# GpSimd's five whole-tensor operations on the attention keys, issued as one piece per token tile

**Profiler page.** One profiled execution on the slowest core, in us unless ns is written; L12 is line 12 of the kernel. 1 busy time (PEld: TensorE's weight loads), 2 busy tenths in 40 slices (PEclk: granted clock), 3 DMA queues, 4 the chain that ended last, 5 costly groups with the idle time before them and its releaser, 6 DMA issues.

```text
span 490.4 us, 8758 instructions
## 1 busy us (share of the span) xinstructions
PE 394.3 (80%) x2696; PEld 268.9 (55%) x2696; DVE 351.4 (72%) x521; ACT 293.4 (60%) x476; POOL 196.2 (40%) x346
## 2 busy tenths in 40 slices
PE   1679999697999947258778888888888676999995
PEld 1557778686878847123434444444444375755553
DVE  4787674547773377599989999999999647554443
ACT  3534431641323326188979989889989944287770
POOL 0755641303530011574434344333334360068882
PEclk9989999987999997655555555555555568899998
DMA  8811000000000019569999999999999910075522
GB/s 291 335 43 43 2 1 1 0 1 0 1 1 1 1 31 214 89 117 172 192 167 188 192 183 193 191 183 195 184 184 189 183 32 2 5 255 175 171 88 86
DMA packets 146552, 56.18 MB, mean 115 GB/s; under 512 B 134992, under 2 KB 143056, under 8 KB 145888
## 3 DMA queue, kind: packets, MB, share of 16 engines
q1 hardware_dynamic: 146528, 55.87, 52.0%
HBM read 21.19 MB, written 1.11 MB: 45 GB/s over the span
## 4 chain that ended last, share of the span: by engine, by line
PE 45%; DVE 20%; DMA 15%; issue 11%; ACT 5%; POOL 2%; SPq 1%; DVEq 0%; POOLq 0%; ACTq 0%
DMA pT<-pu 13%; PE psum L1125 7%; DVE smax L1009 7%; PE psum L1126 6%; PE psum L1127 6%; PE psum L1174 5%; PE psum L1391 4%; PE psum L1414 3%; PE psum L1288 3%; PE psum L1392 3%; PE psum L1145 3%; ACT pu L724 3%; DVE pl L794 2%; PE psum L1304 2%; DMA toki<-in_tok 2%
## 5 line engine op out<-in xcount | busy, mean ns | idle before, releaser
L724 ACT ACTIVATE pu<-psum,smax,qsh 128x1024 uint16<-128x1024 f32 x128 | 153.4, 1202 | 22.2 <-POOL smax L357 13.8
L1009 DVE TENSOR_REDUCE smax<-psum 128x1 f32<-128x1024 f32 x128 | 153.7, 1219 | 12.2 <-POOL qsh L524 5.6
L1304 PE MATMUL psum<-kT,qT 64*128 64x512 bf16 x256 | 77.6, 605 | 27.4 <-ACT pu L724 22.2
L1288 PEld LDWEIGHTS psum<-vint,pT 128*128 128x128 f16 x1024 | 46.8, 106 | 70.8 <-issue 46.9
L357 POOL TENSOR_SCALAR smax<-smax,nqsh 128x1 f32<-128x1 f32 x120 | 32.1, 267 | 100.5 <-DVE smax L1009 100.4
L1288 PE MATMUL psum<-vint,pT 128*128 (+1 forms) x1024 | 61.0, 179 | 13.7 <-DMA pT<-pu 13.5
L595 POOL TENSOR_TENSOR hp<-hp,wb 128x512 f32<-128x512 f32 x32 | 40.4, 1286 | 40.2 <-DMA wb<-router_rows 33.2
L837 DVE TENSOR_TENSOR prod<-gate_s,psum 128x512 f32<-128x512 f32 x34 | 23.3, 685 | 42.7 <-POOL gate_s L472 16.1
L1101 DVE TENSOR_TENSOR hp<-sq,psum 128x512 f32<-128x512 f32 x32 | 20.8, 686 | 25.9 <-ACT sq L784 25.0
L1304 PEld LDWEIGHTS psum<-kT,qT 64*128 64x128 bf16 x256 | 13.5, 101 | 42.3 <-ACT pu L724 31.4
L644 ACT ACTIVATE gate_s<-psum 128x512 f32<-128x512 f32 x34 | 20.2, 595 | 25.6 <-PE psum L1127 25.6
(11 more groups left out here) (206 smaller groups left out, 864.5 us busy)
## 6 DMA issues: line engine op xcount, KB each, us to landing
wb<-router_rows SPq DMA_DIRECT2D x16, 512.0 KB, 3.8
cps<-in_cpw SPq DMA_DIRECT2D x3, 1024.0 KB, 12.5
X<-in_x SPq DMA_DIRECT2D x2, 512.0 KB, 4.1
craw<-in_ctx_t SPq DMA_DIRECT2D x1, 1024.0 KB, 7.8
tab<-in_table SPq DMA_DIRECT2D x1, 1024.0 KB, 10.5
side<-in_upper SPq DMA_DIRECT2D x1, 1024.0 KB, 14.5
e1raw<-in_rwg_t SPq DMA_DIRECT2D x2, 512.0 KB, 8.8
e1raw<-in_rw_t SPq DMA_DIRECT2D x2, 512.0 KB, 9.5
```

Of the source, the lines that this page charges most:

```text
L724: act.activation(part(pu, n, t), scores[slot(n, t)], ACT.Exp, bias=smax[t % 4][:, 1:2], scale=qsh[n % 3][:, t:t + 1], accum_out=zsum[n % 3 ...
L1009: dve.reduce_max(smax[t % 4][:, 0:1], scores[slot(n, t)], AX.X).then_inc(S["reduced"], 1)
L1288: mm = pe.matmul(mixed[:, t * HD:(t + 1) * HD], p[:, c * P:(c + 1) * P], vint[:, c, bass.ds(h * HD, HD)], start=c == 0, stop=c == NT - 1)
L1304: mm = pe.matmul(scores[slot(n, t)][:, b * HALF:(b + 1) * HALF], qT[n % 3][rows, t * P:(t + 1) * P], kT[n % 3][rows, :], start=True, stop= ...
```

**Old kernel.**

| what | value |
|---|---|
| median of 3 runs | 491.35 us |
| the profiled execution, its own time / span | 492.21 us / 490.4 us |
| VectorE busy over the span | 351.4 us (72%) |
| GpSimd busy over the span | 196.2 us (40%) |
| TensorE busy over the span | 394.3 us (80%) |
| VectorE `pl` subtraction (line 794), 16 of 128x512 | 18.7 us in all, mean 1171 ns |
| VectorE `prod` (line 837), one operand in PSUM, 34 of 128x512 | 23.3 us in all, mean 685 ns |
| 105 to 122 us: TensorE busy, granted clock | 13.96 of 17.00 us, 0.80 |
| 122 to 149 us: TensorE busy, granted clock | 26.02 of 27.00 us, 1.00 |
| 149 to 171 us (no GpSimd work): TensorE busy, granted clock | 22.00 of 22.00 us, 1.00 |

**Reference program.**

```python
x = x + _L0_xattn_ref(_layernorm(x), tokens, ctx, ctx, ctx)      # routed gated FFN, 4 experts
x = x + _L0_ffn_ref(_layernorm(x), gate_cp, up_cp, down_cp)       # silu(x Wg) * (x Wu) Wd
x = x + _L1_xattn_ref(_layernorm(x), ctx, Wq, bq, Wkv, bkv, Wp, bp)
x = x + _L1_ffn_ref(_layernorm(x), ...)                           # 16 experts, top 8
# in _L1_xattn_ref:
kv = (cond @ Wkv + bkv).reshape(1, -1, 2, H, hd)                  # H = 16 heads of hd = 16
k, v = kv[:, :, 0], kv[:, :, 1]
s = max(max(abs(k), axis=-1) / 127, 1e-8); k = round(k / s) * s   # per token and head
```

**Change tried.** Each of the five GpSimd operations on `kraw` (bias; division by the scale; multiplication by it; two subtractions of bf16 parts) is issued as eight instructions of 128x256, and VectorE's waits count eight increments in place of one. VectorE's operations stay whole.

```diff
-                    pool.tensor_tensor(kraw[:, :, :], kraw[:, :, :],
-                                       bk[:, :].unsqueeze(1).broadcast_to((P, NT, D)),
-                                       ALU.add).then_inc(S["k_biased"], 1)
+                    for t in range(NT):
+                        pool.tensor_tensor(kraw[:, t, :], kraw[:, t, :], bk[:, :], ALU.add).then_inc(S["k_biased"], 1)
...
                 pool.wait_ge(S["k_scales"], step)
-                pool.tensor_tensor(kg, kg, factor[:, :].unsqueeze(2).broadcast_to((P, NT * HEADS, HD)),
-                                   ALU.mult).then_inc(S["k_steps"], 1)
+                for t in range(NT):
+                    g = kg[:, HEADS * t:HEADS * (t + 1), :]
+                    pool.tensor_tensor(g, g, factor[:, HEADS * t:HEADS * (t + 1)].unsqueeze(2).broadcast_to((P, HEADS, HD)),
+                                       ALU.mult).then_inc(S["k_steps"], 1)
             for part in range(2):
                 pool.wait_ge(S["k_ready"], part + 1)
-                pool.tensor_tensor(kraw[:, :, :], kraw[:, :, :], kparts[:, :, part, 0:D],
-                                   ALU.subtract).then_inc(S["k_steps"], 1)
+                for t in range(NT):
+                    pool.tensor_tensor(kraw[:, t, :], kraw[:, t, :], kparts[:, t, part, 0:D],
+                                       ALU.subtract).then_inc(S["k_steps"], 1)
...
-                dve.wait_ge(S["k_biased"], 1)
+                dve.wait_ge(S["k_biased"], NT)
...
-                dve.wait_ge(S["k_steps"], 1)
+                dve.wait_ge(S["k_steps"], NT)
...
-                    dve.wait_ge(S["k_steps"], part + 2)
+                    dve.wait_ge(S["k_steps"], NT * (part + 2))
```

**Forecast.** The second layer's FFN loop of prod, ph, pl and down-projection sets the pace, TensorE starving where VectorE is late. Gains of 7.0 us less 1.2 and 1.3 give 4.5, so 486.8 us, 8 in 10 between 483.3 and 490.5.

**Outcome.** Run time went down by 1.2%.

The changed kernel takes 486.44 us (median of 6, 484.86 to 493.16) against 492.09 us for the kernel before in the same rounds (491.1 to 493.4): ratio 0.9878, 95% interval 0.9852 to 0.9903: 1.2% faster, clear of the noise. One of its six executions, of 493.16 us, counts as a slow one and is not in the ratio, which compares the others. The profiled execution took 487.46 us with a span of 485.5 us.

A forecast was written before the change was run, and what follows sets the result against it.

The forecast's parts named there:

- The main cause: Second layer's FFN and norm: VectorE operations with two SBUF inputs wait out a whole GpSimd operation; pieces let VectorE in between.
- Taking turns: Four xn behind shift and value roundings behind later pl meet pieces and may alternate with them: about 1.2 us back.
- The fear that VectorE would get in only behind the last piece: Strongest rival: queued pieces follow closely, each wait lasts up to 2 us longer, about 497 us; slower by over 0.5%: 0.13.
- each wait: VectorE's wait for GpSimd shrinks from 1 to 2.6 us to at most 0.7, some 0.35 on average.
- 2.0 us for shift: Tiny shift at 92.09 us, held until the bias ends: 2.0 us removed from the path.
- 1.9 us for the first pl: The pl at 112.25 us, held behind GpSimd's scaling: about 1.9 us removed from the path.
- The casts: Last two splits to bf16, under 3 us of slack behind GpSimd: they wait, 1.3 us of it exposed.
- 0.3 + 1.3 + 1.5: Path gains: 0.3 us at 124.01, where TensorE had work, and 1.3 and 1.5 at the two subtractions.

**Why the prediction was right.**

**The main cause, as forecast.** A VectorE operation with two inputs in SBUF stands still in these traces while one of GpSimd's operations on the keys is running, and it gets in when that one instruction ends. With eight pieces in place of one, the four stretched pl subtractions of the second layer's FFN take 1.17, 1.12, 1.06 and 1.02 us (two more, that were 0.69, now 0.90 and 0.88) where they took 3.07, 1.74, 2.75 and 2.86; free they take 0.69. TensorE had waited for three of the four (3.04, 0.25 and 0.73 us), and the stage from the first to the last product of gate and up falls from 69.29 to 64.43 us. That is 4.86 us, where the medians differ by 5.65 (492.09 and 486.44). With GpSimd's operations cut to 16 of 2048 columns every pl took 0.69 us and the kernel 481.38 us, so it is GpSimd's running, no semaphore, that stretches them. With the first scaling left whole but started behind the pl, that pl took 0.69 us too. A product with one operand in PSUM was not held before: it took its 0.69 us at 140.02 us, beside GpSimd's operation of 139.60 to 143.71.

**The page on it.** The Trainium skill, "SBUF — State Buffer", section "Who interferes with whom", says that VectorE and GpSimd share one pair of SBUF ports, held for a whole instruction by whichever issues first, and that a VectorE instruction with two SBUF inputs (against a GpSimd instruction that reads SBUF), or in a two-port mode, contends for them, the later one being blocked fully. The traces agree for the two inputs: before, the pl at 112.25 us ended 0.55 us behind the end of the GpSimd operation. The four xn, with one tensor input each, were held beside the pieces as well (3.08 us in place of 1.37); no view shows in which mode they ran.

**Taking turns was forecast, its price was set too low.** The fear that VectorE would get in only behind the last piece (497 us) did not come true: that pl takes 1.17 us while GpSimd's pieces go on for 5.14 in all. The forecast left each wait some 0.35 us above the free 0.69; the four pl are 0.48, 0.43, 0.37 and 0.33 above it. But the four xn of the norm went from 1.37 to 3.08 us, which eats 1.71 of the 2.41 us that the tiny shift (2.75 to 0.34) gained: net 0.70 us there. The forecast had 2.0 us for shift and took off 1.2 for all such turns, roundings included; xn alone is above that, and the roundings rose by 1.45 us (four of 0.69 to 0.74, now 0.99 to 1.17), behind pl and thus partly covered.

**A term was missing, and it was a large one.** The sum had 1.9 us for the first pl and nothing for TensorE's clock. TensorE's first two matrix products behind that pl, before and after (in brackets the wait):

```profile
115.37 0.58 PE L1125 MATMUL psum<-dnh,ph 128*128 128x256 f32 x1 [3.04 <-DVE pl L794]
115.75 0.41 PE L1126 MATMUL psum<-dnl,ph 128*128 128x256 f32 x1
```

```profile
112.44 0.38 PE L1127 MATMUL psum<-dnh,ph 128*128 128x256 f32 x1 [1.28 <-DVE pl L796]
112.67 0.28 PE L1128 MATMUL psum<-dnl,ph 128*128 128x256 f32 x1
```

Before, TensorE stood idle for 3.0 us and then ran without a gap from 115.37 to about 121.1 us at 1.2 GHz (granted clock 0.50), where the second product takes 0.41 us in place of 0.28. Half of these 5.75 us is lost, 2.9 us. After, it stood for 1.3 us and stayed at 2.4 GHz (granted clock 1.00). Seen from VectorE's products of gate and up, the third came 1.47 us nearer to the first (1.90 less on pl, 0.43 more on a tiny scale operation that met a piece), and the fourth another 1.27 us nearer (3.14 us behind the third in place of 4.41), for it no longer waits for the slow TensorE. Added up over the stage from windows of half a microsecond (idle time; busy time that the granted clock cost; the rest), in us:

| GpSimd's operations | stage | TensorE idle | lost to the clock | rest |
|---|---|---|---|---|
| whole (before) | 69.29 | 4.0 | 2.9 | 62.4 |
| all in pieces | 64.43 | 2.3 | 0 | 62.1 |
| first scaling in pieces | 67.75 | 4.6 | 0 | 63.1 |
| last three in pieces | 67.77 | 3.2 | 2.9 | 61.6 |
| cut to 16 columns | 63.52 | 1.4 | 0 | 62.1 |

So by this account 2.9 of the 4.9 us that the stage gained are the clock and 1.7 are waiting. The clock's part hangs on the first long pl: with only the last three operations in pieces it still took 3.07 us, and 2.9 us were lost to the clock as before. But the clock's share is no fixed sum. With only the bias in pieces TensorE waited 3.10 us for the same pl and lost 1.7 us to the clock, in place of 2.9. And the clock alone does not give the gain: with only the first scaling in pieces nothing was lost to it, and TensorE idled 0.6 us more than before.

**A term was too large.** The casts were to wait for the slower GpSimd chain, with 1.3 us exposed. One of three waited, for 0.57 us. The forecast read the slack of the last two from the rows as under 3 us; before, GpSimd had ended 3.9 and 2.5 us ahead of them. The later part of the stage gave 2.12 us net against a forecast of 0.3 + 1.3 + 1.5 less its share of the costs: with this it is at TensorE's own pace, for the kernel with GpSimd's work cut to 16 columns takes the same 24.25 us there.

**How much of the agreement is luck.** The gain was forecast as 4.5 us; it measured 5.65, and 4.86 when the changed kernel was run again in another set of rounds (487.46 against 492.32). The mechanism is as forecast, but the sum holds because its misses cancel: the net gain of the norm was 0.7 us by VectorE's rows where 2.0 less the turns had been put, the 1.3 us for the casts hardly came, and the clock, put at nothing, gave what was lacking. That the time itself (486.8 forecast, 486.44 measured) is nearer than the gain is chance too: the forecast started from 491.35 us, and the kernel before measured 492.09 beside the change.

**The shares don't add.** With only the first scaling in pieces, the first four products came 2.75 us faster, as in the full change, but the next two pl grew to 3.03 and 3.18 us, since VectorE, now early, met the next whole operation nearer its start: 1.21 us was lost again, and the stage was 67.75 us. With only the last three in pieces it was 67.77. The two gains are 1.5 us each, together 3.1, where all operations in pieces give 4.86. Starting the first scaling later, whole, behaved like splitting it alone (2.2 us gained, 1.27 lost). With only the bias in pieces it was 1.08 gained and 1.04 lost.

**What stays open.** The kernels with only a part of the change were no faster in time (ratios 0.9984 to 1.0041), though two of them show 1.5 us less in the stage. Their executions spread over 5 us. With only the first scaling in pieces two executions were profiled, 490.73 and 495.25 us. Their stages differ by 0.07 us; 1.5 us of the difference lie ahead of the stage, and 2.5 between attention and the router, a stretch that took 22.7 us in the one, at a granted clock of 0.80 from 390 to 430 us, and 25.2 us in the other, at 0.68. In the nine profiles of all kernels this stretch took 22.6 to 23.0 us seven times, the kernels before and after among them, and 25.2 us twice (the other time with only the bias in pieces). So a lower clock goes with the longer stretch. Whether the partial kernels bring it about, or these were chance executions, was not found.

**What to carry to other kernels.**

Where VectorE is on the path and GpSimd works beside it, compare the longest with the shortest duration of each VectorE group: a long one that ends just behind a GpSimd instruction was, in this kernel, a wait of that instruction's remaining length, and GpSimd's instruction size set it. Cut all the GpSimd operations that can meet the path, not one, since an earlier VectorE meets the next whole one earlier; and keep such pieces from runs of short VectorE operations, each of which paid for a piece here. Look at TensorE's granted clock behind a long wait as well: here it cost 2.9 us behind a wait of 3.0. Judge changes of a per cent by the length of a stage between two marks in the trace, beside the total, for a clock that falls elsewhere can hide them, as it may have done here.

**What the runs showed that was not expected.**

GpSimd's pieces wait for VectorE as well. That VectorE gets in between pieces was forecast, and in the two profiles of the change the pl beside the first scaling took 1.17 and 1.16 us; but single pieces stretched in turn from about 620 to 1072 ns, which the sum of 0.73 us for each had left out.

A VectorE operation on 2 elements per partition with one tensor input (the scale of the values) took 0.60 us beside a piece, against 0.17 alone, so here the wait was far longer than the work. The reduction right before it, over 2048 elements, ran its usual 2.27 us beside the same pieces.

An execution of the same kernel can start its FFN stage 1.2 us earlier (12.93 against 11.71 us from the norm's reciprocal to the first product) for a granted clock of 1.00 in place of 0.92 from 84 to 105 us. In the five profiles with the bias whole TensorE stood idle for 3.9 us ahead of the norm's transposes, and its clock fell to 0.50 behind them each time (13.6 to 14.4 us to the first product). With the bias in pieces it stood for 3.2 us, and the clock fell in one of three profiles. So pieces for the bias may be worth more than the 0.7 us of VectorE's rows; three profiles don't settle it.
